# P times V of an attention kernel: the remainder's three products of 65 keys stacked into two

## The chip, the cores and the metric

The kernel runs on one core of one Trainium2 chip. The metric is the device time of one execution in microseconds (us), from the first to the last instruction of the slowest core; with one core, that is this core. Durations of single instructions come from one profiled execution.

## The reference

Two layers follow each other, each a cross attention and a feed-forward network, on 4 batches of 256 tokens of width 256, with 1601 context rows per batch. The change touches the attention of layer 0 alone: 16 heads of 128 in 4 groups that share keys and values, and the keys are the 1601 context rows followed by the 256 tokens themselves (causal).

```python
q = rope(rms_norm(x @ wq)); k = rope(rms_norm(x @ wk)); v = x @ wv
k_ctx = rms_norm(ctx @ wk_ctx); v_ctx = ctx @ wv_ctx
k_full, v_full = concat(k_ctx, k), concat(v_ctx, v)
x = x + (softmax(q k_full^T / sqrt(128) + causal) v_full) @ wo
# then: ternary FFN, linear attention on ctx, mixture of 8 experts (top 2)
```

1601 = 12 x 128 + 65, so the context makes 12 full tiles of keys and a remainder of 65 keys.

## The kernel before, in words

All matrix products are done in float16 with each float32 operand split in two, a high part (rounded) and a low part (what the rounding left): a product a b becomes a_h b_h + a_h b_l + a_l b_h, three matmuls. The splits are made by ScalarE (high) and VectorE (low), and for one stretch of columns by GpSimd (both).

Layer 0's attention is cut into 16 groups g (4 batches x 4 key/value heads) of 8 units u. A unit is one query head and one half of the tokens (lt = u % 2), 128 query rows. For each unit:

- `qk` (L1483) fills four PSUM banks with scores. The last bank holds the self keys and the remainder: `span(lt)` = 193 or 321 columns.
- VectorE takes the row maximum (L1903 to L1911); ScalarE makes `exp` into `pr` (columns 0 to 1023) and `pr_end` (the rest, 705 or 833 columns; L1688).
- The split into `ph` and `pl`: ScalarE and VectorE take `pr` (L1592, L1923); of `pr_end`, GpSimd makes all of `ph` and the last 193 or 321 columns of `pl` (`split_last`, L2156 and L2159), VectorE the first 512 columns of `pl` (L1923).
- SyncE turns `ph` and `pl` into `pT_h` and `pT_l` with one DMA transpose each (L1253, L1256), 14 or 15 tiles of 128 keys; columns past the remainder's 65 were set to zero once.
- `pv` (L1502) multiplies with the values: for each of 14 or 15 tiles, `pT_h` by `v_h` (L1510) and by `v_l` (L1511), and then `pT_l` by `v_h` (L1514). Column 128 of `v_h` is 1 and sums up the denominator. The tile of the remainder uses 65 of the 128 rows.

While a group runs its units, keys, queries and values of the next group are made from jobs in the same instruction streams (`JOBS_AT`, by unit): `piece` products on TensorE, squares and copies on ScalarE, norms and rotary embedding on GpSimd (`pieces`, L2128 to L2135; `rope`, L2143 to L2148; placed by `POOL_AT`), transposes of the finished keys on TensorE (`kq`: L1453, L1457, L1461), copies back, and DMA transposes of queries. `kq` 5, the first job of unit 4, needs the rotated self keys; `kq` 3, the last job of unit 5 ahead of `pv`, needs the norm of context pieces 8 and 9.

Every engine runs its stream in the order in which it is written, and waits for semaphores. GpSimd's order in a group is written by the loop below: for each unit u, first the split of unit u + 1, and then the items of `POOL_AT[u]`. So what GpSimd owes to the next group's keys stands behind the splits. `v_h` and `v_l` have two halves, by the parity of the group, so those of the next group are filled while this one's are read.

```python
POOL_AT = [["q00", "q01"], [(1,), "q10"], ["q11", (2, 3)], ["k", (4, 5)], [(6, 7), (8, 9)], [], [], [(0,)]]
for u in range(UNITS):
    ...
        split_last(g, u + 1)
    ...
    for e in items:
        rope(e, to) if isinstance(e, str) else pieces(e, to)
```

## Time and profile before

| | |
|---|---|
| three timed runs | 1247.07, 1247.98 (median), 1250.52 us |
| the profiled execution, its span | 1249.8 us |
| TensorE (PE) | busy 1150.7 us, 92% |
| TensorE's weight loads | busy 884.5 us, 71% |
| VectorE (DVE) | busy 1013.1 us, 81% |
| ScalarE (ACT) | busy 816.0 us, 65% |
| GpSimd (POOL) | busy 823.1 us, 66% |
| chain that ended last | PE 70%, DVE 12%, ACT 6%, POOL 5%, DMA 3% |
| L1510, L1511, L1514 (P times V) | 1856 matmuls each |

The span is that of the one profiled execution, from its first to its last instruction; no other time of it is given. It lies 1.8 us above the median of the three timed runs and inside their spread. Groups 0 to 15 fill the stretch from about 142 to 1056 us; before it lie the loads, layer 1's summary and the preparation of group 0, behind it the rest of both layers. A group takes about 57 us, a unit about 7.2 us. The busy shares are means over all of this. Busy time of matmuls is modelled, since they overlap; how fast TensorE goes is read from the distance between the starts of matmuls.

### The profile page before, as it was taken

How to read it: one execution, taken by the hardware profiler on the slowest of the kernel's cores; microseconds unless marked ns; L12 is line 12 of the kernel's file. 1: busy time of each engine (PE TensorE's matmuls, PEld its weight loads, DVE VectorE, ACT ScalarE, POOL GpSimd, SP SyncE). 2: the span in 40 equal slices, each digit the busy share in tenths (PEclk: the TensorE clock that was granted, in tenths of full speed). 3: DMA queues.
4: the chain of work that ended last, by engine and by line, in shares of the span. 5: the costliest groups of instructions: out<-in, count | busy, mean ns of one | idle time of the engine just before them, and what ended most of it. 6: DMA issues, size and time to landing. Idle time of an engine off the chain costs nothing.

```text
span 1249.8 us, 30134 instructions
## 1 busy us (share of the span) xinstructions
PE 1150.7 (92%) x11339; PEld 884.5 (71%) x11339; DVE 1013.1 (81%) x1950; ACT 816.0 (65%) x1897; POOL 823.1 (66%) x1004
## 2 busy tenths in 40 slices
PE   4988799999999999999999999999999987568898
PEld 3976477777778777777777787777777766336556
DVE  6676788988888888888888988889888887996752
ACT  4665577777767777777767677777777644347441
POOL 4884587786869596877869596868768632761132
PEclk9989899999999999999999999999999998789899
DMA  9990579778897778798788888777877999141043
GB/s 264 285 207 26 119 143 175 155 157 169 180 179 158 163 148 154 164 193 169 152 167 143 170 152 166 147 158 156 154 155 155 188 189 252 37 78 25 1 85 85
DMA packets 603889, 188.19 MB, mean 151 GB/s; under 512 B 581312, under 2 KB 596816, under 8 KB 603488
## 3 DMA queue, kind: packets, MB, share of 16 engines
q1 hardware_dynamic: 602720, 182.85, 71.1%
q0 software_dynamic: 1024, 3.42, 0.9%
q8 instruction: 90, 1.47, 0.5%
q14 instruction: 55, 0.45, 0.1%
HBM read 32.72 MB, written 8.26 MB: 33 GB/s over the span
## 4 chain that ended last, share of the span: by engine, by line
PE 70%; DVE 12%; ACT 6%; POOL 5%; DMA 3%; SPq 2%; issue 2%; ACTq 0%; POOLq 0%; DVEq 0%
PE PS L1342 15%; PE PS L1344 14%; PE PS L1343 14%; PE PS L1514 7%; PE PS L1510 6%; PE PS L1511 6%; DVE mx L1903 2%; DMA pT_l<-pl 2%; DVE pl L1923 2%; SPq L1203 1%; ACT pr L1688 1%; PE PS L1461 1%; PE PS L1470 1%; DMA rows_of_l<-ctx 1%; DVE wo_l L968 1%
## 5 line engine op out<-in xcount | busy, mean ns | idle before, releaser
L1903 DVE TENSOR_REDUCE mx<-PS 128x1 f32<-128x512 f32 (+2 forms) x512 | 295.9, 621 | 107.7 <-PE PS L1344 106.3
L1510 PE MATMUL PS<-v_h,pT_h 128*128 128x129 f16 (+1 forms) x1856 | 225.0, 221 | 2.0 <-DMA pT_h<-ph 1.3
L1511 PE MATMUL PS<-v_l,pT_h 128*128 128x128 f16 (+1 forms) x1856 | 224.9, 220 | 0.0
L2156 POOL CAST ph<-pr_end 128x705 f16<-128x705 f32 (+1 forms) x128 | 108.2, 846 | 164.3 <-ACT pr_end L1688 164.2
L1342 PE MATMUL PS<-kT_h,qT_h 128*128 128x512 f16 (+2 forms) x512 | 181.5, 355 | 15.9 <-ACT pr L1688 15.9
L1688 ACT ACTIVATE pr<-PS,nb 128x1024 f32<-128x1024 f32 x128 | 144.5, 1129 | 65.4 <-DVE nb L1911 65.4
L1510 PEld LDWEIGHTS PS<-v_h,pT_h 128*128 128x128 f16 (+1 forms) x1856 | 182.3, 98 | 6.0 <-DMA pT_h<-ph 2.9
L1511 PEld LDWEIGHTS PS<-v_l,pT_h 128*128 128x128 f16 (+1 forms) x1856 | 182.5, 98 | 2.5
L1344 PE MATMUL PS<-kT_h,qT_l 128*128 128x512 f16 (+2 forms) x512 | 180.6, 353 | 0.0
L1343 PE MATMUL PS<-kT_l,qT_h 128*128 128x512 f16 (+2 forms) x512 | 180.5, 353 | 0.0
L1923 DVE TENSOR_TENSOR pl<-pr,ph 128x1024 f16<-128x1024 f32 x128 | 174.9, 1366 | 0.0
L1658 ACT ACTIVATE sq<-PS 128x128 bf16<-128x128 f32 (+1 forms) x368 | 99.2, 284 | 111.7 <-PE PS L1344 111.4
L1514 PE MATMUL PS<-v_h,pT_l 128*128 128x129 f16 (+1 forms) x1856 | 130.4, 221 | 8.6 <-DMA pT_l<-pl 8.3
L1592 ACT ACTIVATE ph<-pr 128x1024 f16<-128x1024 f32 x128 | 137.3, 1072 | 0.0
L1514 PEld LDWEIGHTS PS<-v_h,pT_l 128*128 128x128 f16 (+1 forms) x1856 | 113.6, 98 | 10.1 <-DMA pT_l<-pl 9.9
L1688 ACT ACTIVATE pr_end<-PS,nb 128x705 f32<-128x705 f32 (+1 forms) x128 | 118.1, 923 | 3.7 <-DVE pl L1923 3.7
L1342 PE MATMUL PS<-wc_h,ctx 128*128 128x256 f16 (+1 forms) x416 | 113.7, 273 | 1.6 <-DVE v_l L1885 1.6
L1343 PE MATMUL PS<-wc_l,ctx 128*128 128x256 f16 (+1 forms) x416 | 113.6, 273 | 0.0
L1344 PE MATMUL PS<-wc_h,ctx 128*128 128x256 f16 (+1 forms) x416 | 113.6, 273 | 0.0
L1923 DVE TENSOR_TENSOR pl<-pr_end,ph 128x512 f16<-128x512 f32 x128 | 111.5, 871 | 0.7 <-issue 0.6
L2159 POOL TENSOR_TENSOR pl<-pr_end,ph 128x193 f16<-128x193 f32 (+1 forms) x128 | 96.4, 753 | 20.2 <-DMA pT_l<-pl 1.3
L2129 POOL TENSOR_TENSOR rs<-rs,mhalf 128x4 f32<-128x4 f32 (+1 forms) x97 | 101.2, 1043 | 7.6
(291 smaller groups left out, 2848.8 us busy)
## 6 DMA issues: line engine op xcount, KB each, us to landing
stage<-in_ctxT SPq DMA_DIRECT2D x8, 800.5 KB, 8.1
weights_kept<-relay SPq DMA_DIRECT2D x30, 128.0 KB, 2.2
ctx_kept<-ctx SPq DMA_DIRECT2D x4, 800.5 KB, 10.7
ctx<-ctx_kept SPq DMA_DIRECT2D x8, 400.2 KB, 4.1
relay<-in_w_lanes SPq DMA_DIRECT2D x14, 204.9 KB, 3.6
stage<-in_wq SPq DMA_DIRECT2D x4, 512.0 KB, 4.6
relay<-in_wo SPq DMA_DIRECT2D x4, 512.0 KB, 4.2
pT_h<-ph SPq DMA_TRANSPOSE x128, 3.9
```

What stands on the lines that cost most here:

```text
L1342: mm(o, ah, bh, start=start, stop=False)
L1343: mm(o, ah, bl, start=False, stop=False)
L1344: return mm(o, al, bh, start=False, stop=stop)
L1510: mm(PS[:, OB, 0:DH + 1], pT_h[0:rows, slot, t, :], v_h[0:rows, par, v, :], start=t == 0, stop=False)
L1511: mm(PS[:, OB, 0:DH], pT_h[0:rows, slot, t, :], v_l[0:rows, par, v, :], start=False, stop=False)
L1514: last = mm(PS[:, OB, 0:DH + 1], pT_l[0:rows, slot, t, :], v_h[0:rows, par, v, :], start=False, stop=t == len(tiles) - 1)
L1592: copy = lambda o, i, scale=1.0: act.activation(o, i, ACT.Copy, scale=scale)
L1688: act.activation(o, i, ACT.Exp, bias=nb[:, slot:slot + 1], scale=SCALE).then_inc(exp_done, 1)
L1903: dve.reduce_max(mx[:, c:c + 1], PS[:, c, 0:cols(u % LT, c)], AX_X).then_inc(mx_part, 1)
L1923: dve.tensor_tensor(pl[:, slot, at], src, ph[:, slot, at], ALU.subtract).then_inc(p_lo_made, 1)
L2129: last = pool.tensor_tensor(rs[:, 0:n], rs[:, 0:n], mhalf[:, 0:n], ALU.pow)
L2156: pool.tensor_copy(ph[:, slot, HALF:LAST + w], pr_end[:, 0:BANK + w]).then_inc(pool_hi, 1)
```

## The change

P times V of the remainder took three products of 65 rows each: high by high, high by low, low by high. After the change it takes two, whose rows are fuller:

- the first uses all 128 rows: rows 0 to 64 are `ph` of the 65 keys, against `v_h`; rows 65 to 127 are `ph` of the first 63 keys once more (`SPARE` = 63), against the `v_l` rows of these keys;
- the second uses 67 rows (`STACK`): rows 0 to 64 are `pl` of the 65 keys, against `v_h`; rows 65 and 66 are `ph` of the last two keys, against their `v_l` rows.

To make the P side, GpSimd's `split_last` writes two more pieces per unit, out of `pr_end`: 63 columns into `ph` behind the remainder (where zeros were), and 2 columns into `pl` behind it. The width of the DMA transposes stays. To make the V side, SyncE moves rows between partitions by three DMAs per group: `stack_low` (two DMAs, after unit 2 of the group before) and `stack_high` (one, after unit 4). `v_l` becomes one column wider, since its last tile now holds a copy of `v_h` with the column of ones. Semaphores `pool_hi` and `pool_lo` count two per unit; SyncE waits for both, VectorE's `p_lo` for the first alone, ScalarE's next `exp` into `pr_end` for both of `pool_lo`. TensorE waits once per group for the three moves. VectorE sets the column of ones anew at the start (a few memsets more, once).

```diff
+SPARE = P - CREM
+STACK = 2 * CREM - SPARE
...
-    return [(t, P) for t in range(SELF)] + [(SELF + j, P) for j in reversed(range(lt + 1))] + [(REM, CREM)]
+    return list(range(SELF)) + [SELF + j for j in reversed(range(lt + 1))]
...
-        v_l = sm("v_l", [P, 2, KT_N, DH], F16)
+        v_l = sm("v_l", [P, 2, KT_N, DH + 1], F16)
...
-                sp.wait_ge(pool_hi, n + 1)
+                sp.wait_ge(pool_hi, 2 * n + 2)
...
-                sp.wait_ge(pool_lo, n + 1)
+                sp.wait_ge(pool_lo, 2 * n + 2)
...
+            def stack_low(g):
+
+                par = g % 2
+                sp.wait_ge(vs_lo, v_done(PIECES.index("rem"), g))
+                sp.dma_start(v_h[CREM:P, par, REM, 0:DH], v_l[0:SPARE, par, REM, 0:DH]).then_inc(rem_moved, 16)
+                sp.dma_start(v_l[CREM:STACK, par, REM, 0:DH], v_l[SPARE:CREM, par, REM, 0:DH]).then_inc(rem_moved, 16)
+
+            def stack_high(g):
+                par = g % 2
+                sp.wait_ge(rem_moved, 48 * g + 32)
+                sp.dma_start(v_l[0:CREM, par, REM, :], v_h[0:CREM, par, REM, :]).then_inc(rem_moved, 16)
...
+                    if u == 2 and not last:
+                        stack_low(g + 1)
+                    if u == 4 and not last:
+                        stack_high(g + 1)
...
+            stack_low(0)
             for lt in range(LT):
                 turn_queries(lt, 0)
+            stack_high(0)
...
+                    pe.wait_ge(rem_moved, 48 * (g + 1))
                 wait(pe, o_done, n)
-                for t, (v, rows) in enumerate(tiles):
-                    mm(PS[:, OB, 0:DH + 1], pT_h[0:rows, slot, t, :], v_h[0:rows, par, v, :], start=t == 0, stop=False)
-                    mm(PS[:, OB, 0:DH], pT_h[0:rows, slot, t, :], v_l[0:rows, par, v, :], start=False, stop=False)
+                for t, v in enumerate(tiles):
+                    mm(PS[:, OB, 0:DH + 1], pT_h[:, slot, t, :], v_h[:, par, v, :], start=t == 0, stop=False)
+                    mm(PS[:, OB, 0:DH], pT_h[:, slot, t, :], v_l[:, par, v, 0:DH], start=False, stop=False)
+                t = len(tiles)
+                mm(PS[:, OB, 0:DH + 1], pT_h[:, slot, t, :], v_h[:, par, REM, :], start=False, stop=False)
                 pe.wait_ge(turned_lo[slot], 16 * (n // 2) + 16)
-                for t, (v, rows) in enumerate(tiles):
-                    last = mm(PS[:, OB, 0:DH + 1], pT_l[0:rows, slot, t, :], v_h[0:rows, par, v, :],
-                              start=False, stop=t == len(tiles) - 1)
-                last.then_inc(pv_done, 1)
+                for t, v in enumerate(tiles):
+                    mm(PS[:, OB, 0:DH + 1], pT_l[:, slot, t, :], v_h[:, par, v, :], start=False, stop=False)
+                t = len(tiles)
+                mm(PS[:, OB, 0:DH + 1], pT_l[0:STACK, slot, t, :], v_l[0:STACK, par, REM, :], start=False, stop=True)\
+                    .then_inc(pv_done, 1)
...
-                    wait(act, pool_lo, n)
+                    wait(act, pool_lo, 2 * n)
...
-                    dve.wait_ge(pool_hi, n + 1)
+                    dve.wait_ge(pool_hi, 2 * n + 1)
...
+                rem = BANK + w - CREM
                 pool.tensor_copy(ph[:, slot, HALF:LAST + w], pr_end[:, 0:BANK + w]).then_inc(pool_hi, 1)
+                pool.tensor_copy(ph[:, slot, LAST + w:LAST + w + SPARE], pr_end[:, rem:rem + SPARE]).then_inc(pool_hi, 1)
                 wait(pool, turned_lo[slot], 16 * (n // 2))
-                pool.wait_ge(pool_hi, n + 1)
+                pool.wait_ge(pool_hi, 2 * n + 2)
+                pool.tensor_copy(pl[:, slot, LAST + w:LAST + w + STACK - CREM], pr_end[:, rem + SPARE:BANK + w])\
+                    .then_inc(pool_lo, 1)
```

GpSimd's row in the middle of a group, with the split of unit 4 between the norm of pieces 2 and 3 (`kr`, 384 columns) and the rotary embedding of the self keys (`k` in `POOL_AT[3]`), reads before:

```order
L2135 TENSOR_TENSOR kr<-kr,rs 128x384 [waits pool_step]
L2156 CAST ph<-pr_end 128x705 [waits turned_hi0,exp_done]
L2159 TENSOR_TENSOR pl<-pr_end,ph 128x193 [waits pool_hi,turned_lo0]
L2143 TENSOR_TENSOR rot<-kr,tab 128x256 [waits rope_done,pc_norm]
L2144 TENSOR_TENSOR rot<-kr,tab 128x2x64 [waits pool_step]
L2147 TENSOR_TENSOR rot<-kr,tab 128x2x64
L2148 TENSOR_TENSOR kr<-rot 128x256 [waits pool_step]
```

The same place after the change:

```order
L2164 TENSOR_TENSOR kr<-kr,rs 128x384 [waits pool_step]
L2186 CAST ph<-pr_end 128x705 [waits turned_hi0,exp_done]
L2187 CAST ph<-pr_end 128x63
L2190 CAST pl<-pr_end 128x2 [waits pool_hi,turned_lo0]
L2192 TENSOR_TENSOR pl<-pr_end,ph 128x193
L2172 TENSOR_TENSOR rot<-kr,tab 128x256 [waits rope_done,pc_norm]
L2173 TENSOR_TENSOR rot<-kr,tab 128x2x64 [waits pool_step]
```

Two short casts stand in each split, and everything behind it on GpSimd has moved by two places per split.

SyncE's row around units 2 and 3 of a group, from the transposes of unit 2 to the first one of the next group's queries, reads before:

```order
L1253 DMA_TRANSPOSE pT_h<-ph 128x14x128 [waits pv_done,pool_hi,p_hi_made]
L1256 DMA_TRANSPOSE pT_l<-pl 128x14x128 [waits pool_lo,p_lo_made]
L1253 DMA_TRANSPOSE pT_h<-ph 128x15x128 [waits pv_done,pool_hi,p_hi_made]
L1256 DMA_TRANSPOSE pT_l<-pl 128x15x128 [waits pool_lo,p_lo_made]
L1262 DMA_TRANSPOSE qT_h<-qn_h 128x4x128 [waits q_lo]
```

After the change:

```order
L1257 DMA_TRANSPOSE pT_h<-ph 128x14x128 [waits pv_done,pool_hi,p_hi_made]
L1260 DMA_TRANSPOSE pT_l<-pl 128x14x128 [waits pool_lo,p_lo_made]
L1266 DMA v_h<-v_l 63x128 [waits vs_lo]
L1267 DMA v_l<-v_l 2x128
L1257 DMA_TRANSPOSE pT_h<-ph 128x15x128 [waits pv_done,pool_hi,p_hi_made]
L1260 DMA_TRANSPOSE pT_l<-pl 128x15x128 [waits pool_lo,p_lo_made]
L1278 DMA_TRANSPOSE qT_h<-qn_h 128x4x128 [waits q_lo]
```

The two moves of `stack_low` stand ahead of the transposes of unit 3; the move of `stack_high` stands in the same way ahead of those of unit 5.

## Rows read from the trace of the kernel before

**Rows 1.** The page: busy time of each engine.

```profile
PE 1150.7 (92%) x11339; PEld 884.5 (71%) x11339; DVE 1013.1 (81%) x1950; ACT 816.0 (65%) x1897; POOL 823.1 (66%) x1004
```

**Rows 2.** Waits of TensorE, 250 to 995 us: total us, times, longest us.

```profile
PE PS L1342 <- ACT pr L1688: 8.4, 13, 0.7
PE PS L1514 <- DMA pT_l<-pl: 0.6, 2, 0.4
PE PS L1457 <- POOL kr L2148: 0.5, 1, 0.5
```

**Rows 3.** Timeline of TensorE, P times V of one unit: start us, us.

```profile
602.75 0.22 PE L1510 MATMUL PS<-v_h,pT_h 128*128 128x129 f16 x1
...
604.27 0.22 PE L1511 MATMUL PS<-v_l,pT_h 65*128 65x128 f16 x1
```

**Rows 4.** Windows: one dense stretch of GpSimd in group 8 (us, busy per engine).

```profile
599.37:638.20 38.83, 38.14 (x397) 29.73 (x396) 33.02 (x65) 30.05 (x85) 35.91 (x46) 1.00 0.81 154
```

**Rows 5.** Timeline of GpSimd in that stretch: start us, us, [idle before].

```profile
599.37 0.88 POOL L2156 CAST ph<-pr_end 128x833 f16<-128x833 f32 x1 [1.60 <-ACT pr_end L1688]
...
626.21 1.06 POOL L2148 TENSOR_TENSOR kr<-rot 128x256 f32<-128x256 f32 x1
...
637.21 1.04 POOL L2135 TENSOR_TENSOR kr<-kr,rs 128x512 f32<-128x512 f32 x1
638.20 0.78 POOL L2156 CAST ph<-pr_end 128x705 f16<-128x705 f32 x1
```

**Rows 6.** Timeline of TensorE, transposes of the finished keys, group 8.

```profile
628.45 0.39 PE L1457 MATMUL PS<-ident,kr 128*128 128x128 f32 x2
...
634.70 0.60 PE L1461 MATMUL PS<-ident,kr 128*128 128x128 f32 x4
638.41 1.04 PE L1461 MATMUL PS<-ident,kr 128*128 128x128 f32 x8
```

**Rows 7.** The same two engines at the end of the stretch, group 14.

```profile
980.34 1.04 POOL L2135 TENSOR_TENSOR kr<-kr,rs 128x512 f32<-128x512 f32 x1
981.54 1.04 PE L1461 MATMUL PS<-ident,kr 128*128 128x128 f32 x8
```

**Rows 8.** The same in group 4, and in group 0.

```profile
407.81 1.04 POOL L2135 TENSOR_TENSOR kr<-kr,rs 128x512 f32<-128x512 f32 x1
410.19 1.04 PE L1461 MATMUL PS<-ident,kr 128*128 128x128 f32 x8
167.19 1.32 POOL L2156 CAST ph<-pr_end 128x705 f16<-128x705 f32 x1 [1.33 <-ACT pr_end L1688]
183.71 0.63 PE L1461 MATMUL PS<-ident,kr 128*128 128x128 f32 x4 [0.66 <-POOL kr L2135]
```

**Rows 9.** GpSimd by line and shape: count, busy us, mean ns.

```profile
L2128 POOL TENSOR_TENSOR rs<-ss,eps_rms 128x4 f32<-128x4 f32 x80 | 39.8, 497 | 47.6 <-ACT qr L1592 39.8 <-DVE kr L2046 3.0 <-DVE qr L2046 2.7
L2105 POOL CAST f_h<-f_s 65x256 f16<-65x256 f32 x4 | 1.6, 391 | 2.9 <-DVE f_s L1835 2.9
```

**Rows 10.** Lines L2156 and L987 of GpSimd: ns min/median/max.

```profile
L2156 POOL CAST ph<-pr_end x128: 770/880/1320, 136.6 to 1041.8; 128x705 f16<-128x705 f32 x64, 128x833 f16<-128x833 f32 x64
L987 POOL TENSOR_TENSOR shift<-mv,rstd x12: 196/197/217, 1046.0 to 1191.6; 128x2 f32<-128x2 f32 x12
```

**Rows 11.** Timeline of VectorE and GpSimd at one moment of the stretch.

```profile
603.49 1.68 DVE L1923 TENSOR_TENSOR pl<-pr,ph 128x1024 f16<-128x1024 f32 x1
...
604.23 1.52 POOL L2143 TENSOR_TENSOR rot<-qr,tab 128x256 f32<-128x256 f32 x1
```

**Rows 12.** Timeline of SyncE's issues, units 2 and 3 of group 8.

```profile
612.85 1.54 SPq L1256 DMA_TRANSPOSE pT_l<-pl  x1
616.05 1.52 SPq L1253 DMA_TRANSPOSE pT_h<-ph  x1
```

**Rows 13.** SyncE's plain copies, and waits of TensorE from 1000 to 1070 us.

```profile
593.22 1.07 SPq L1282 DMA_DIRECT2D weights_kept<-relay  x2
...
PE PS L1514 <- DMA pT_l<-pl: 5.1, 3, 2.2
```

More of the change, by code:

```diff
@@ L391, in build @@
         rows_in = [sem(f"rows_in{i}") for i in range(SLOTS)]
+        rem_moved = sem("rem_moved")
         pc_mm, pc_copy, pc_norm = (sem(f"pc_{n}") for n in ("mm", "copy", "norm"))
@@ L1871, in _ @@
             for par in range(2):
-                dve.memset(v_h[:, par, :, DH:DH + 1], 1.0)
+                dve.memset(v_h[:, par, 0:REM, DH:DH + 1], 1.0)
+                dve.memset(v_l[:, par, REM, DH:DH + 1], 0.0)
+                link(dve.memset(v_h[:, par, REM, DH:DH + 1], 0.0))
+                dve.memset(v_h[0:CREM, par, REM, DH:DH + 1], 1.0)
             for lt in range(LT):
@@ L1884, in piece_lo @@
                     v = PS[0:rows, bank, 0:n * 2 * DH].rearrange("p (t d) -> p t d", d=2 * DH)[:, :, DH:]
-                    dve.scalar_tensor_tensor(v_l[0:rows, par, t:t + n, :], v, 1 / WS, v_h[0:rows, par, t:t + n, 0:DH],
+                    dve.scalar_tensor_tensor(v_l[0:rows, par, t:t + n, 0:DH], v, 1 / WS, v_h[0:rows, par, t:t + n, 0:DH],
                                              ALU.mult, ALU.subtract).then_inc(vs_lo, 1)
```

## The prediction

> **What bounds the kernel now.** I read the busy times first: TensorE is busy 92% of the span, and GpSimd, whose work grows, 66% [rows 1]. Then what TensorE waits for in the steady middle, 250 to 995 us: 9.5 us in 745 in all, nearly all of it for ScalarE's exp, 0.6 us for the transposes of P [rows 2]. So TensorE sets the pace there, by its own instructions. Then how fast it goes: P times V of a unit runs from 602.75 to 604.27 us with 28 matmuls, 27 steps of 0.056 us [rows 3]; the rows of the remainder, with 65 of 128 rows, keep that step. A matmul taken away is worth 0.056 us if nothing else is late.
>
> That last condition is the question, and the mean of 66% does not answer it. GpSimd's work in a group is lumped: dense from the split of unit 1 to the norm of pieces 8 and 9, and loose behind it. In group 8 the stretch lasts from 599.37 to 638.20, and GpSimd is busy for 35.91 of these 38.83 us in 46 instructions [rows 4]; the 2.92 us between are handoffs of 0.06 us each, and its timeline shows idle time only ahead of the first [rows 5]. What it owes to TensorE comes at the end of this queue. The rotated self keys are ready at 626.21 + 1.06 = 627.27 us and TensorE takes them at 628.45: slack 1.18 us. The last norm is ready at 637.21 + 1.04 = 638.25; the transposes that need it are the last four of eight from 638.41, and four take 1.04 - 0.60 = 0.44 us, so they start at 638.85: slack 0.60 us [rows 5, 6]. Group 14 gives the same: 981.38 against 981.98, 0.60 us [rows 7]; 13 of the 15 groups that prepare a next one keep this pattern. The other two are group 4 (408.85 against 410.63, slack 1.78) and group 0, where TensorE already waited 0.66 us for this very norm [rows 8]. GpSimd is a second bound, about half a microsecond behind the first.
>
> **The change part by part.** The base is the profiled execution of 1249.8 us, 1.8 us above the median of 1247.98; I add the difference to the median.
>
> *Removed:* one matmul in each of 128 units, 128 x 0.056 = 7.2 us of TensorE, 0.45 us per group. One more column in the last matmul is nothing against the 129 it has.
>
> *Added on GpSimd:* two casts per unit, of 63 and of 2 columns, ahead of all that comes later in its row. A cast of 705 columns takes 0.770 us undisturbed [rows 10], one of 256 columns 0.391 [rows 9]; that is 0.84 ns per column and 0.175 us fixed. So 63 columns cost 0.228 and 2 columns 0.177, together 0.40 us per unit. From below: two fixed parts, 0.35 us; nothing less, as the smallest instruction that the trace shows here, two columns wide, takes 0.196 us [rows 10]. From above: operations of four columns in this very stretch average 0.497 us [rows 9], which makes 0.99 us a unit. I take 0.40, as the casts follow a cast that is mostly undisturbed (of all 128 the median is 0.880 for both widths together) and resemble it in kind. The wait for `pool_hi` was there before and moves to the second cast.
>
> Ahead of the self keys stand the splits of units 1 to 4, so they come 4 x 0.40 = 1.6 us later; slack is 1.18, less about 5 x 0.056 that TensorE is early, so TensorE waits there some 0.7 us. Ahead of the last norm stand five splits: 2.0 us later than now against the start of the stretch. Nothing in the stretch is idle to absorb it. The start of the stretch itself hangs on ScalarE's exp of unit 1, and this on TensorE's scores, which follow the late transposes; between them TensorE is only two units' matmuls faster, 0.11 us. So the period of a group grows by 2.0 - 0.60 (measured slack) - 0.11 = 1.3 us, where it would have shrunk by 0.45. In 13 groups: +16.5 us. Group 4: 2.0 - 1.78 - 0.11, about 0. Group 0: its 1.33 us of idle time ahead of the split at 167.19 [rows 8] takes up the casts of units 1 to 3, those of two later splits remain, +0.7. The last group prepares nothing: TensorE saves 0.28 us in the five units that do not wait for `pT_l` [rows 13]. Sum: 16.5 + 0 + 0.7 - 0.3 = +17 us, to **1265 us**.
>
> *The shared path of VectorE and GpSimd.* A rotary step of GpSimd that started at 604.23, while VectorE subtracted two SBUF operands until 605.17, ended at 605.75 after 1.52 us [rows 11]: 0.58 us behind VectorE; it seems to have stood still until VectorE was through, which makes up to 0.94 us of the 1.52 a stall. Shifted by 0.4 to 2 us, GpSimd's row meets VectorE at other places. I count no change on the mean and one such meeting, 0.9 us, more or less per stretch as bounds: 13 x 0.9 = 12 us. The Trainium skill says it more strictly (SBUF — State Buffer, section "Who interferes with whom"): the port pair that VectorE and GpSimd share is an exclusive lock. By this rule each short cast can be held for a whole VectorE instruction however little it moves, which is the third rival below; the row above agrees with the lock, none shows how often a cast of two columns would meet it.
>
> *Later consumers of the splits.* SyncE's transpose of `ph` waits for the second cast, that of `pl` for VectorE's half, which is later. TensorE hardly waits for either now, 0.6 us in 745 [rows 2], and when it is held up by the norms they gain on it. VectorE's `p_lo` in units 5 and 6 will wait for the delayed `ph`; TensorE, late by as much, hides that. I cost this at nothing; without that cover it would be at most the same delay again, once per group.
>
> *Added on SyncE:* three small copies per group. Two plain copies are issued in 1.07 us [rows 13]. `stack_low` stands after `pT_l` of unit 2, issued until 614.39, ahead of `pT_h` of unit 3, issued at 616.05 [rows 12]: 1.66 us free, and GpSimd's part of that `ph` will be later still. Behind the waiting copy are only these transposes; its own wait, for VectorE's split of the remainder's values, is ended by the instruction that VectorE runs right after `p_lo`. `stack_high` needs one issue, after unit 4. TensorE needs the rows at the next group's start, three units later, some 20 us. Nothing, with 1 us per group (15 us) if the cover is gone. The memsets are once, some tenths of a microsecond.
>
> **The rivals.**
>
> *TensorE keeps the lead: faster.* If the casts cost GpSimd next to nothing, or if it loses less time to VectorE than before, the norms come in time and the matmuls are gained: less 7.2 us, plus the share of the last group's three waiting units, 1241 us. It decides at 0.60 us per stretch of five splits, 0.12 us a split. For it: 92% against 66%. Against: two instructions cannot take 0.12 us where the shortest takes 0.196.
>
> *Partly hidden: no change.* 0.12 to 0.22 us of net delay per split, by a favourable meeting with VectorE (0.9 us back per stretch leaves 1.1 us, +0.4 us per group): 1246 to 1253 us.
>
> *Each short cast meets the lock: much slower.* 0.497 us each as the four-column operations [rows 9], 5 x 0.99 = 5.0 us per stretch, +4.3 us per group, 15 groups: 1309 us. Against: those stand behind VectorE's subtractions, the casts mostly ahead of them.
>
> *SyncE's moves hold the transposes.* If a copy's landing, not only its issue, delayed the transposes behind it, unit 4 or 5 would make TensorE wait for `pT_h`, about 1 us per group on a kernel that otherwise gains 7: 1241 + 15 = 1256 us. It decides when the 1.66 us of cover [rows 12] are used up. Against: copies of similar kind stand there now and TensorE does not wait.
>
> **How the numbers follow.** The forecast has 0.69, the faster rival 0.09, the partly hidden one 0.11, the lock 0.06, SyncE 0.05. A measurement of this kernel tells 0.3%, 3.7 us, from no change: faster is below 1244.2, slower above 1251.7. Faster 0.10; same 0.10, as a part of the partly hidden case is slower; slower 0.80. The forecast's own range comes from 0.35 us a unit and 0.9 us given back (+0.1 us per group, about 1250) to 0.40 and 0.9 lost (+2.2 us, about 1277). I take 1250 to 1282; the top reaches a little toward the lock, the bottom into the partly hidden case.
>
> **What would show it.** Right: TensorE's waits name GpSimd's `kr` at the transposes of the keys (L1457, L1461 in the old numbering) with 1.5 to 2 us per group, some 20 to 28 us in all; GpSimd's share of the chain rises from 5% to over a third; the casts of 63 and 2 columns average 0.2 to 0.25 us; the period of a group grows from (981.38 - 638.25) / 6 = 57.2 us [rows 5, 7] to 58.5; P times V shows 42.5 matmuls a unit instead of 3 x 1856 / 128 = 43.5 at the same step. Wrong: no waits for `kr`, or casts far from 0.2 us, or a dense stretch that stays at 38.8 us; a new wait for `pT_h` in units 3 or 5 would speak for SyncE.

## The result and the profile after

The changed kernel takes **1264.5 us** (median of 4 runs, 1260.2 to 1267.7) against 1249.3 (4 runs, 1247.1 to 1254.2): ratio 1.0113, interval 1.009 to 1.0135. That is 1.1% slower, within a microsecond of the forecast. Its profiled execution took 1260.2 us, with a span of 1258.4.

First the page of the changed kernel, with the lines that answer to [rows 1], the DMA queue and the chain:

```profile
PE 1139.7 (91%) x11211; PEld 874.2 (69%) x11211; DVE 1005.8 (80%) x1956; ACT 814.8 (65%) x1897; POOL 873.5 (69%) x1260
...
q1 hardware_dynamic: 605184, 183.38, 76.2%
...
POOL 37%; PE 31%; DVE 15%; ACT 7%; issue 5%; DMA 3%; SPq 2%; POOLq 0%; ACTq 0%; DVEq 0%
```

The same lines of the kernel before:

```profile
q1 hardware_dynamic: 602720, 182.85, 71.1%
...
PE 70%; DVE 12%; ACT 6%; POOL 5%; DMA 3%; SPq 2%; issue 2%; ACTq 0%; POOLq 0%; DVEq 0%
```

TensorE does 128 matmuls less and is busy 11 us less, and has lost the chain to GpSimd, 5% to 37%. GpSimd's mean rose by only 3 points. One line moved that no step of the prediction spoke of: the DMA queue is busy 76.2% instead of 71.1%, with 0.3% more bytes.

Where TensorE waits in the steady middle, 250 to 1000 us (total, times, longest), against [rows 2]:

```profile
PE PS L1479 <- POOL kr L2177: 14.3, 13, 1.2
PE PS L1364 <- ACT pr L1714: 9.5, 13, 0.7
PE PS L1539 <- DMA pT_l<-pl: 1.3, 2, 0.7
```

L1479 is the transpose of the self keys (kq5). Once per group TensorE now stands there for GpSimd's k rope. Three moments of GpSimd's timeline (start us, us): the start of unit 1's split in groups 1 and 14, and the dense stretch of group 8, against [rows 5]:

```profile
194.70 1.28 POOL L2186 CAST ph<-pr_end 128x833 f16<-128x833 f32 x1 [0.55 <-ACT pr_end L1714]
...
601.82 0.88 POOL L2186 CAST ph<-pr_end 128x833 f16<-128x833 f32 x1 [1.60 <-ACT pr_end L1714]
602.64 0.23 POOL L2187 CAST ph<-pr_end 128x63 f16<-128x63 f32 x1
603.01 0.19 POOL L2190 CAST pl<-pr_end 128x2 f16<-128x2 f32 x1
...
630.96 0.72 POOL L2177 TENSOR_TENSOR kr<-rot 128x256 f32<-128x256 f32 x1
...
640.94 1.04 POOL L2164 TENSOR_TENSOR kr<-kr,rs 128x512 f32<-128x512 f32 x1
...
950.40 0.88 POOL L2186 CAST ph<-pr_end 128x833 f16<-128x833 f32 x1 [1.60 <-ACT pr_end L1714]
```

The same split of the kernel before, groups 1 and 14:

```profile
199.22 1.28 POOL L2156 CAST ph<-pr_end 128x833 f16<-128x833 f32 x1 [0.55 <-ACT pr_end L1688]
...
942.65 0.88 POOL L2156 CAST ph<-pr_end 128x833 f16<-128x833 f32 x1 [1.60 <-ACT pr_end L1688]
```

A group took (942.65 - 199.22) / 13 = 57.19 us and takes (950.40 - 194.70) / 13 = 58.13: +0.94. This "mean period of groups 1 to 13" is the measure of all experiments below, because the parts around the groups differ by some 5 us from one execution to the next. Where a difference of a few tenths is at stake, it reads finer than the medians. TensorE's granted clock has a part in those 5 us. From 60 to 140 us, ahead of the groups (columns as in [rows 4]: granted clock, DMA share and GB/s come last), the kernel before was granted 0.91:

```profile
60.00:140.00 80.00, 66.24 (x498) 51.63 (x495) 55.29 (x103) 45.78 (x122) 45.19 (x50) 0.91 0.52 111
```

and the changed kernel 1.00:

```profile
60.00:140.00 80.00, 63.93 (x530) 50.61 (x527) 61.84 (x118) 50.94 (x135) 52.53 (x59) 1.00 0.56 114
```

The window of that dense stretch (length, then busy time of PE, PEld, DVE, ACT, POOL; granted clock, DMA share, GB/s), against [rows 4]:

```profile
601.82:642.02 40.20, 38.48 (x397) 29.91 (x396) 34.03 (x65) 30.26 (x85) 37.34 (x56) 1.00 0.89 152
```

The five splits hold ten instructions more. This window reaches 0.1 us into the next split, the one of [rows 4] does not; from the start of the first split to the end of the last norm it is 38.88 us before and 40.16 after, +1.3. And TensorE at the two transposes, against [rows 6]:

```profile
631.83 0.41 PE L1479 MATMUL PS<-ident,kr 128*128 128x128 f32 x2 [0.98 <-POOL kr L2177]
...
641.81 1.04 PE L1483 MATMUL PS<-ident,kr 128*128 128x128 f32 x8
```

It waits 0.98 us at kq5 (1.16 to 1.19 in most groups), and at the last norm it does not wait: the norm ends at 641.98, its four transposes start at 642.25, slack 0.27 us instead of 0.60. At kq5 it starts 0.14 to 0.15 us behind the end of the k rope in every group, although it has waited for it. So a slack of 0.15 us is the handoff itself, and none is left there.

### The profile page after: what moved, and what is told of

It is laid out like the page before. It is cut to its first block, busy times and chain, and to the rows that moved or that the text cites. A ratio compares the mean times of both kernels' runs of the same rounds, so it can differ in the third digit from the quotient of the medians.

```text
span 1258.4 us, 30203 instructions
## 1 busy us (share of the span) xinstructions
PE 1139.7 (91%) x11211; PEld 874.2 (69%) x11211; DVE 1005.8 (80%) x1956; ACT 814.8 (65%) x1897; POOL 873.5 (69%) x1260
## 3 DMA queue, kind: packets, MB, share of 16 engines
q1 hardware_dynamic: 605184, 183.38, 76.2%
q8 instruction: 89, 1.46, 0.5%
## 4 chain that ended last, share of the span: by engine, by line
POOL 37%; PE 31%; DVE 15%; ACT 7%; issue 5%; DMA 3%; SPq 2%; POOLq 0%; ACTq 0%; DVEq 0%
PE PS L1364 7%; PE PS L1366 7%; PE PS L1365 6%; POOL rot L2172 5%; POOL qr L2177 5%; POOL rot L2173 4%; DVE mx L1932 4%; POOL rot L2176 4%; POOL ph L2186 4%; POOL pl L2192 3%; POOL rs L2158 3%; DVE pl L1952 2%; POOL qr L2164 2%; PE PS L1539 2%; PE PS L1533 2%
## 5 line engine op out<-in xcount | busy, mean ns | idle before, releaser
L1533 PE MATMUL PS<-v_h,pT_h 128*128 128x129 f16 x1728 | 210.9, 221 | 1.6 <-DMA pT_h<-ph 0.9
L1534 PE MATMUL PS<-v_l,pT_h 128*128 128x128 f16 x1728 | 210.9, 220 | 0.0
L1533 PEld LDWEIGHTS PS<-v_h,pT_h 128*128 128x128 f16 x1728 | 168.6, 98 | 5.3 <-DMA pT_h<-ph 2.2
L1534 PEld LDWEIGHTS PS<-v_l,pT_h 128*128 128x128 f16 x1728 | 169.1, 98 | 2.5
L1952 DVE TENSOR_TENSOR pl<-pr,ph 128x1024 f16<-128x1024 f32 x128 | 164.1, 1282 | 0.0
L1539 PE MATMUL PS<-v_h,pT_l 128*128 128x129 f16 x1728 | 122.3, 221 | 10.1 <-DMA pT_l<-pl 10.1
L1539 PEld LDWEIGHTS PS<-v_h,pT_l 128*128 128x128 f16 x1728 | 105.9, 98 | 12.4 <-DMA pT_l<-pl 12.3
L2158 POOL TENSOR_TENSOR rs<-rs,mhalf 128x4 f32<-128x4 f32 (+1 forms) x97 | 96.5, 995 | 7.6
L1618 ACT ACTIVATE o_s<-PS,rden 128x128 f32<-128x128 f32 x128 | 49.2, 385 | 81.0 <-DVE rden L1973 80.9
```

The source lines that it names most:

```text
L1533: mm(PS[:, OB, 0:DH + 1], pT_h[:, slot, t, :], v_h[:, par, v, :], start=t == 0, stop=False)
L1534: mm(PS[:, OB, 0:DH], pT_h[:, slot, t, :], v_l[:, par, v, 0:DH], start=False, stop=False)
L1539: mm(PS[:, OB, 0:DH + 1], pT_l[:, slot, t, :], v_h[:, par, v, :], start=False, stop=False)
L1618: copy = lambda o, i, scale=1.0: act.activation(o, i, ACT.Copy, scale=scale)
L1952: dve.tensor_tensor(pl[:, slot, at], src, ph[:, slot, at], ALU.subtract).then_inc(p_lo_made, 1)
L2158: last = pool.tensor_tensor(rs[:, 0:n], rs[:, 0:n], mhalf[:, 0:n], ALU.pow)
```

## The experiments

All were timed in five rounds beside the kernel before. Results side by side (ratio to before with its interval; mean period of groups 1 to 13, us; TensorE's waits for `kr` and for `pT_l`, us, from 250 to 1000):

```
kernel              ratio                    period  kr    pT_l
before              1                        57.19    0.5   0.6
the change          1.0113 [1.009, 1.0135]   58.13   14.3   1.3
e2_casts_only       1.0176 [1.0155, 1.0198]  58.31   13.2   0.5
e3_casts_twice      1.04   [1.0378, 1.0423]  60.33   27.5   1.1
e1_no_casts         1.0032 [1.0014, 1.0051]  57.10    0.6   6.0
e4_act_dve          1.005  [1.0033, 1.0066]  57.41    3.4   8.0
f1_before_64        1.0025 [1.0008, 1.0041]  57.41    0.5   6.2
f2_aligned          1.0136 [1.0111, 1.0162]  58.26   14.4   2.5
f3_al_act_dve       1.0044 [1.0022, 1.0065]  57.41    2.4   7.6
f4_al_no_casts      1.0011 [0.9994, 1.0028]  57.21    0.6   7.5
g1_at_256           1.0117 [1.0094, 1.0141]  58.07   15.3   0.3
g2_256_no_casts     0.9978 [0.9962, 0.9995]  56.98    0.6   0.4
g3_256_act_dve      1.0021 [1.0003, 1.004]   57.20    3.6   2.2
g6_256_keys         1.0071 [1.0044, 1.0097]  57.85   10.2   0.9
```

### Which part costs: the casts or the rest

**e2_casts_only**: the kernel before with the two casts, all 43.5 matmuls.

```
                 rem = BANK + w - CREM
                 pool.tensor_copy(ph[:, slot, HALF:LAST + w], pr_end[:, 0:BANK + w]).then_inc(pool_hi, 1)
+                pool.tensor_copy(ph[:, slot, LAST + w:LAST + w + SPARE], pr_end[:, rem:rem + SPARE]).then_inc(pool_hi, 1)
...
+                pool.tensor_copy(pl[:, slot, LAST + w:LAST + w + STACK - CREM], pr_end[:, rem + SPARE:BANK + w])\
+                    .then_inc(pool_lo, 1)
```

> The kernel before with the two short GpSimd casts alone (they write into columns that nothing reads as keys); all 43.5 matmuls a unit stay, and no DMA moves. If GpSimd's queue sets the period, TensorE's eight matmuls per group are worth nothing there except the two between the last norm and the next exp: period 58.1 to 58.2 us, time 1264 to 1268 us, close to the changed kernel. If costs and gains simply add: 7 us above the changed kernel, 1271 to 1273 us, period 58.5 us. If the casts are harmless: 1249 us.

Measured: 1272.1 us against 1248.7, period 58.31, TensorE's waits from 250 to 1000:

```profile
PE PS L1460 <- POOL kr L2151: 13.2, 13, 1.1
```

The casts alone make the whole loss and the whole wait: +1.12 us a group. The time is nearer the additive rival, but the period lies only 0.18 above the changed kernel's, so under GpSimd's lead the matmuls still give 0.18 us a group. Part of the rest of the time stands in group 0: there TensorE waited 3.61 us for the k rope, its granted clock fell to the lower of its two levels, 1.2 GHz, for 6.8 us, and the group took 61.2 us in the profile against 58.8 in that of the changed kernel.

**e1_no_casts**: the changed kernel without the two casts (the remainder's products read the zeros that were set once, so `ph` times `v_l` of the remainder is left out); moves and stacked matmuls stay.

```
-                pool.tensor_copy(ph[:, slot, LAST + w:LAST + w + SPARE], pr_end[:, rem:rem + SPARE]).then_inc(pool_hi, 1)
...
-                pool.tensor_copy(pl[:, slot, LAST + w:LAST + w + STACK - CREM], pr_end[:, rem + SPARE:BANK + w])\
-                    .then_inc(pool_lo, 1)
```

> The changed kernel without the two short GpSimd casts; the moves of value rows by SyncE and the stacked matmuls stay. The products of P's high part with the low part of the remainder's values are left out thereby (their P columns stay zero). If GpSimd's casts are what makes the change slower: TensorE does not wait for kr any more, the period of a group falls from 58.0 to about 56.7 us (57.1 before, less 8 x 0.056), and the time is 1241 to 1244 us beside 1249 of the kernel before, ratio 0.993 to 0.996. If the moves by DMA or the fuller matmuls cost it: the period stays above 57.5 us and the time above 1255 us.

Measured: 1252.4 us against 1248.7, slightly slower than before where a gain was expected. In the place of the gain stands a new wait, none of it GpSimd's:

```profile
PE PS L1364 <- ACT pr L1714: 7.2, 11, 0.7
PE PS L1539 <- DMA pT_l<-pl: 6.0, 9, 2.0
```

So the casts are not all that the change brought. The transposes of P are late.

**e3_casts_twice**: two further casts in each unit, of 59 and of 2 columns, into columns that no product uses.

```
+                end = LAST + w + STACK - CREM
+                pool.tensor_copy(pl[:, slot, end + 2:LAST + w + SPARE], pr_end[:, rem + 2:rem + SPARE - 2])
+                pool.tensor_copy(pl[:, slot, end:end + 2], pr_end[:, rem:rem + 2])
```

> The changed kernel with the two short casts made twice in each split (59 and 2 columns more, into columns that no product uses). If GpSimd's queue sets the pace, each microsecond there is one of the period: 5 x 0.40 = 2.0 us more per group at most, 1.5 if VectorE's and GpSimd's meetings give back a quarter as they did at first: period 59.5 to 60.0 us, time 1286 to 1295 us, and TensorE waits for kr both ahead of the self keys and ahead of the last norm. If something else sets the period: less than 0.5 us per group, below 1272 us.

Measured: 1300.7 us, period 60.33, 2.2 above the changed kernel, waits:

```profile
PE PS L1479 <- POOL kr L2177: 23.8, 12, 2.3
...
PE PS L1483 <- POOL kr L2164: 3.7, 5, 0.7
```

The second pair costs 2.2 us a group where the first cost 1.12, but not all of it is GpSimd's. The last norm ends only 1.5 us later (41.7 against 40.2 us behind the start of the stretch, medians), and in 8 of the 13 groups TensorE then comes more than 1 us after it. In just these groups its granted clock fell, for 3.4 us, behind its wait at kq5. Of the group that begins at 626 us, the transpose at kq5 and the windows around the fall:

```profile
656.63 0.41 PE L1479 MATMUL PS<-ident,kr 128*128 128x128 f32 x2 [2.02 <-POOL kr L2177]
```

```profile
657.60:661.00 3.40, 3.40 (x13) 1.65 (x12) 2.10 (x4) 0.00 (x0) 3.12 (x8) 0.51 0.38 79
661.00:664.00 3.00, 3.00 (x46) 2.88 (x44) 2.93 (x7) 1.61 (x8) 2.78 (x4) 1.00 1.13 166
```

0.51 is the 1.2 GHz level: at it the matmuls of 512 columns start 0.43 us apart instead of 0.22. The eight groups with a fall take 60.6 us on the mean, the five without one 59.9, within the 59.5 to 60.0 that was expected. So the second pair costs about 1.8 us by GpSimd's row, and 0.7 us more where the clock fell. With the slack used up, nearly all of five pairs of 0.42 us, 2.1 us, reaches the period.

**e4_act_dve**: the 63 columns on ScalarE behind its own `p_hi`, the 2 columns on VectorE ahead of `p_lo`'s first half; GpSimd's row is that of before.

```
                 copy(ph[:, slot, 0:HALF], pr[:, slot, :]).then_inc(p_hi_made, 1)
+                act.wait_ge(exp_done, 2 * n + 2)
+                copy(ph[:, slot, at:at + SPARE], pr_end[:, rem:rem + SPARE]).then_inc(p_hi_made, 1)
...
+                    dve.tensor_copy(pl[:, slot, to:to + STACK - CREM], pr_end[:, rem + SPARE:rem + CREM]).then_inc(p_lo_made, 1)
```

> The changed kernel with the same copies on other engines: the 63 columns on ScalarE, behind its own high part, and the 2 columns on VectorE, ahead of its low part of pr_end. GpSimd's row is that of the kernel before. If GpSimd was the cost and the others have room: no waits for kr, period 56.7 to 57.0 us, 1242 to 1247 us. If the loss moves along with the copies (ScalarE's 0.24 us more per unit delays the exp that TensorE already waits for, 0.7 us once per group): period 57.2 to 57.8 us, 1250 to 1258 us, with the wait of L1342's line for exp grown beyond 1 us per group.

Measured: 1255.4 us, period 57.41. Most of the loss is gone with the casts off GpSimd, but again TensorE waits 8.0 us for `pT_l`.

### Why the transposes are late: the address

Versions with the wider `v_l` land `pT_h` and `pT_l` 4.5 to 4.6 and 4.2 to 4.3 us after issue (medians), the kernel before 3.9 and 3.6, e2 3.8 and 3.6. The widening shifts everything declared behind `v_l` by 64 bytes per partition: `ph`, `pl`, `pT_h`, `pT_l` started at multiples of 256 bytes and now start at odd multiples of 64. (In the program as it is built `ph` starts at byte 190208 of a partition before, 743 x 256, and at 190272 after. The first two expectations below call the old place a multiple of 128, which it is too.)

**f1_before_64**: the kernel before, and nothing but

```
         v_l = sm("v_l", [P, 2, KT_N, DH], F16)
+        gap = sm("gap", [P, 16], F32)
```

> The kernel before with 64 unused bytes per partition declared behind v_l, and nothing else: no copies, no moves, all 43.5 matmuls of a unit. ph, pl, pT_h and pT_l start 64 bytes further on (multiples of 128 become odd multiples of 64), where the wider v_l puts them in the changed kernel. Question: why the DMA transposes take 4.3 to 4.5 us from issue to landing in the changed kernel and in it without its copies, against 3.6 to 3.9 in the kernel before. Theory of the address: packets of 256 bytes take a mean of about 23 ns instead of 20.8 (some 79% of them 18 ns instead of 94%), pT_h lands in about 4.5 us at the median, pT_l in 4.3, TensorE's waits for pT_l rise to 3 to 5 us between 250 and 1000, and the time is 1251 to 1256. Rival, that the three small moves of value rows or SyncE's later issues slow them: nothing changes, 3.9 and 3.6 us, 94% at 18 ns, time within 0.2% of before.

Measured: 1253.2 us against 1250.8, period 57.41, landing 4.6 and 4.2 us, waits for `pT_l` 6.2. Windows from 250 to 995 us (columns as above; the last but one is the DMA share), of the kernel before:

```profile
250.00:995.00 745.00, 735.21 (x7825) 577.57 (x7823) 639.18 (x1212) 540.71 (x1380) 558.95 (x705) 1.00 0.81 162
```

and of f1_before_64:

```profile
250.00:995.00 745.00, 732.65 (x7808) 576.14 (x7807) 637.19 (x1210) 537.67 (x1369) 556.01 (x703) 1.00 0.90 161
```

The same bytes keep the DMA engines busy 90% instead of 81% of the time. An unused gap of 64 bytes does all that the rival ascribed to the moves. The Trainium skill has a rule for it (DMA: Bandwidth & Descriptors, section "How a descriptor splits into AXI transactions"): a transaction, the piece in which a transfer moves its data, must start at a multiple of 256 bytes, so a row of 256 bytes that starts elsewhere needs two. The runs agree with it in direction: off such a multiple the same packets took longer on the mean (table below). But most of them, 78 to 80%, still took the short 18 ns.

**f2_aligned**: the changed kernel with `mx` and `mr` declared ahead of `ph`, a shift of 128 in all.

```
+        mx = sm("mx", [P, CHUNKS], F32)
+        mr = sm("mr", [P, 1], F32)
         ph = sm("ph", [P, 2, KEYS], F16)
```

> The changed kernel, whole, with the two small tensors mx and mr declared ahead of ph instead of behind pT_l, which puts ph, pl, pT_h and pT_l at multiples of 128 bytes again; the program is otherwise the same. Theory of the address: 94% of the 256-byte packets at 18 ns, transposes back to 3.9 and 3.6 us, no waits of TensorE for pT_l beyond those of the kernel before; as the changed kernel's groups are held by GpSimd's k rope (1.2 us each), the time comes down only by those waits, 1 to 4 us: 1260 to 1264. Theory of the moves: packets and time as in the changed kernel, about 1264.

Measured: 1266.3 us, landing 4.5 and 4.2, DMA share 0.87 as in the changed kernel. Multiples of 128 do not do; the expectation named the wrong step. **f3_al_act_dve** and **f4_al_no_casts** had the same placement and so say nothing on good addresses. They repeat e4 and e1.

```
 f3: f2's declarations + e4's copies        f4: f2's declarations + e1's missing casts
```

> As f2_aligned, and the 63 columns of p_hi are copied by ScalarE behind its own p_hi copy and the 2 columns by VectorE ahead of p_lo's first half; GpSimd's row is the one of the kernel before. The same copies with the unaligned tensors took 1255.4, with 6.4 us of waits for pT_l and groups of 59.3, 57.9 and 58.5 us among ones of 57.0. Theory of the address: those waits go, all groups 56.9 to 57.1, time 1246 to 1250, even with the kernel before or slightly under it. Theory that ScalarE's and VectorE's copies make the waits (p_lo later by some 0.15 us): the waits stay, 1253 to 1256.

> As f2_aligned but without the two GpSimd copies (the remainder's products then read old columns, part of P is left out of P times V): the moves and the two stacked matmuls alone. The same without the alignment took 1252.4 with 3.9 us of waits for pT_l. Theory: with the transposes back at 3.6 to 3.9 us the groups are 56.6 to 56.9 and the time 1243 to 1247, so that the removed matmuls do bring what is left of 7.2 us after GpSimd's k rope, which has no slack at kq5. Rival, that the matmuls bring nothing because GpSimd holds every group: 1248 to 1250.

Measured: 1255.4 and 1252.3 us, waits for `pT_l` 7.6 and 7.5 us, periods 57.41 and 57.21. Both missed their expectations (1246 to 1250, and 1243 to 1247) with the placement that these rested on.

**g1_at_256**: the changed kernel, placed so that all four start at multiples of 256 bytes.

```
-        v_l = sm("v_l", [P, 2, KT_N, DH + 1], F16)
+        v_lm = sm("v_lm", [P, 2, KT_N * DH + 1], F16)
+        v_l = v_lm[:, :, 0:KT_N * DH].rearrange("p s (t d) -> p s t d", d=DH)
+        v_end = v_lm[:, :, REM * DH:REM * DH + DH + 1]
...
-        pr_end = sm("pr_end", [P, BANK + span(1)], F32)
...
         pT_l = sm("pT_l", [P, 2, KT_N, P], F16)
+        pr_end = sm("pr_end", [P, BANK + span(1)], F32)
```

> The changed kernel, whole, with its tensors placed so that ph, pl, pT_h and pT_l start at multiples of 256 bytes, as in the kernel before: v_l gets the extra column at the end of its row alone instead of in every tile (32 bytes more instead of 64), and pr_end is declared behind pT_l. Odd multiples of 64 (the changed kernel, and the kernel before with 64 bytes ahead) and odd multiples of 128 both had 79% of the 256-byte packets at 18 ns. Theory, a multiple of 256 is what the fast packets want: 94% at 18 ns, transposes 3.9 and 3.6 us, no waits of TensorE for pT_l beyond before's; GpSimd's k rope still holds each group by 1.2 us, so 1258 to 1263. Rival, that the address has nothing to do with it in this kernel and the moves slow the transposes too: 4.5 and 4.3 us, 1264 to 1266.

Measured: 1264.9 us, period 58.07; landing 4.2 and 3.6 us. Window of the same stretch:

```profile
250.00:995.00 745.00, 719.67 (x7603) 563.38 (x7601) 619.01 (x1191) 533.65 (x1371) 589.51 (x902) 1.00 0.80 159
```

`pT_l` lands as fast as before, with all three moves in place. The median of `pT_h` stays at 4.2, where 3.9 was expected, but that does not come from the moves: the `pT_h` behind them land after 3.6 us (unit 3) and 3.7 (unit 5) at the median, against 3.6 and 3.9 before. The records of the 256-byte packets from 250 to 900 us say it most plainly:

```
                      at 18 ns   mean of one
before                94.5%      20.8 ns
f1_before_64          80.2%
the change            78.9%      22.9 ns
f2_aligned            78.4%
g1_at_256             94.2%
g2_256_no_casts       94.3%
```

But the time did not come down as expected (1258 to 1263): the changed kernel's groups stand at GpSimd's k rope anyway, so a late transpose costs nearly nothing there, 0.06 us a group.

**g2_256_no_casts**: g1 without the casts (part of P left out as in e1).

> As g1_at_256, without the two GpSimd copies (the remainder's products read old columns, part of P is left out of P times V): moves and stacked matmuls alone with undisturbed transposes. With slowed ones this took 1252.3 to 1252.4, with groups of 59.2, 57.8, 57.1 and 57.5 us among ones of 56.8 to 56.9. Theory: all groups 56.8 to 57.1, time 1245 to 1248, 0.2 to 0.4% under the kernel before; that, some 0.2 us in a group out of 0.45, is what the matmuls are worth. Rival, that the moves hold something themselves: above 1249.

Measured: 1247.6 us against 1250.3, period 56.98. As expected: 0.22% faster, the interval just off 1. This is what the removed matmuls bring without the casts and with fast transposes: 0.21 us a group, not 0.45. The diff to g1 is that of e1.

**g3_256_act_dve**: g1 with e4's copies; all of P times V is computed.

> As g1_at_256, with the 63 columns copied by ScalarE and the 2 by VectorE, GpSimd's row as before (this computes all of P times V). With slowed transposes 1255.4. Theory of the address: typical groups stay at 57.0, the long ones (59.3, 57.9, 58.5) fall to 57.0 to 57.4, time 1247 to 1250, no difference from before. Rival, that the copies make p_lo and the row behind it late by themselves: the long groups stay over 57.7 and the time is over 1252.

Measured: 1253.5 us against 1250.3, period 57.20. Half of each: the group of 59.3 us fell to 57.9 and that of 58.5 to 57.1, but three still take 57.7 to 57.9, and in most groups TensorE waits 0.2 us for the k rope. The two copies here, by line and shape (busy us, mean ns):

```profile
L1955 DVE CAST pl<-pr_end 128x2 f16<-128x2 f32 x128 | 36.3, 283 | 2.2 <-POOL ph L2194 2.2
...
L1620 ACT ACTIVATE ph<-pr_end 128x63 f16<-128x63 f32 x128 | 34.5, 270 | 0.0
```

They are no cheaper than on GpSimd, only less in the way. The period equals that of before, the median is 0.2% above it. None of the versions that compute all of P times V beats the kernel before.

### Which consumer of GpSimd's row binds

**g6_256_keys**: g1 with GpSimd's row in another order.

```
-POOL_AT = [["q00", "q01"], [(1,), "q10"], ["q11", (2, 3)], ["k", (4, 5)], [(6, 7), (8, 9)], [], [], [(0,)]]
+POOL_AT = [["q00", "q01"], [(1,), "q10"], [(2, 3), "k"], [(4, 5), "q11"], [(6, 7), (8, 9)], [], [], [(0,)]]
```

> The changed kernel, whole, with tensors at multiples of 256 bytes as in g1_at_256, and GpSimd's row in another order: the self keys' norm and the k rope stand ahead of the second q rope (q11) instead of behind it, which goes behind the norm of pieces 4 and 5. The amount of GpSimd work ahead of the last norm of a group is the same. In g1_at_256 TensorE waits 1.16 to 1.24 us for the k rope at kq5 and 0 at kq3, where it comes 0.27 to 0.30 us behind the last norm; groups 57.99 and 58.08. Theory, the whole row ahead of the last norm is what binds: without the wait at kq5 TensorE arrives 1.2 us earlier at kq3 and waits there 0.9; a group gains 0.3 us only, 57.7 to 57.8, time 1259 to 1262. Rival, the k rope alone binds: waits nearly gone, groups 56.8 to 57.1, time 1248 to 1252. A third way: q11, three microseconds later, is late for ScalarE's qn_h, and ScalarE's waits appear; groups over 58.

Measured: 1258.4 us against 1249.2, typical groups 57.67 and 57.72. TensorE's waits from 250 to 1000, first of g1_at_256:

```profile
PE PS L1481 <- POOL kr L2179: 15.3, 13, 1.2
```

and of g6_256_keys, with its transposes of the keys in group 8:

```profile
PE PS L1485 <- POOL kr L2166: 10.2, 12, 0.9
```

```profile
632.83 0.39 PE L1481 MATMUL PS<-ident,kr 128*128 128x128 f32 x2
...
642.78 0.60 PE L1485 MATMUL PS<-ident,kr 128*128 128x128 f32 x4
644.30 0.63 PE L1485 MATMUL PS<-ident,kr 128*128 128x128 f32 x4 [0.92 <-POOL kr L2166]
```

The k rope now ends 4.6 us ahead of L1481, and the wait has moved to L1485, the last norm, 0.8 to 0.9 us as foretold. The time came out just under the 1259 to 1262 that went with it. The whole row binds, and the order decides where TensorE pays: 0.35 us lie between the two orders in the typical group, 0.22 on the mean of groups 1 to 13.

## Why the prediction was right, and where it was not

**The second bound.** Right. It saw that GpSimd at 66% was half a microsecond behind TensorE in one stretch of the group, that the casts stand in that stretch, and that TensorE would wait for `kr`. e2 shows that the casts alone bring the waits and all of the loss; g2, without them, is the only version that is faster.

**Price of the casts.** Right undisturbed: lines L2187 and L2190 (min/median/max ns) gave

```profile
L2187 POOL CAST ph<-pr_end x128: 229/235/1227, 131.7 to 1051.1; 128x63 f16<-128x63 f32 x128
```

```profile
L2190 POOL CAST pl<-pr_end x128: 187/188/701, 132.0 to 1051.5; 128x2 f16<-128x2 f32 x128
```

against 228 and 177 worked out. The means, 250 and 295 ns, are higher: 32 of the 128 casts of two columns took 0.46 to 0.70 us, 17 of them while VectorE made a subtraction. All of them lie outside the dense stretches of groups 1 to 14, whose ten casts take 2.10 to 2.13 us in all. The mean of the second lies outside the 0.2 to 0.25 us that the prediction named.

**The stretch grows by 2.0 us.** Mis-sized: 38.77 to 40.23 us in the median group, to the end of the last norm, +1.46, and +1.62 with the casts alone. Five pairs of 0.42 are 2.1, so 0.5 to 0.65 us came back; the prediction's bound of ±0.9 us for other meetings with VectorE held it.

**Slack of 0.60 us at the last norm is used up, and TensorE waits 0.7 us at kq5 and the rest at the norm.** This step failed. The wait at kq5 is 1.17 us, there is none at the norm, and 0.27 to 0.30 us of the slack there stay unused. In group 8 the k rope came 1.96 us later instead of 1.6, and TensorE, held at kq5, also comes later to the norm. Part of the 0.60 was never to be had: 0.15 us is the handoff. The terms as measured: stretch +1.46, less 0.32 of slack used, less 0.16 by which the part behind the norm became shorter (three matmuls of 0.056 us would be 0.17), is +0.98 in the typical group and +0.94 on the mean, where the prediction had 2.0 - 0.60 - 0.11 = 1.3. All in all TensorE waited for `kr` 14.3 us in the middle, not 20 to 28. g6 shows both consumers as the prediction imagined them, in an order in which only the second one binds.

**The matmuls.** The step of 0.056 us held, but the gain that the faster rival drew from it, 0.45 us a group, is not there: g2 gains 0.21. In g2 the self keys' slack at kq5 is 0.15 us, with GpSimd's row the same as before, where it was 1.18 [rows 5, 6]. Its timelines, GpSimd first, then VectorE and TensorE, in group 8:

```profile
624.04 1.66 POOL L2179 TENSOR_TENSOR kr<-rot 128x256 f32<-128x256 f32 x1
```

```profile
623.90 1.21 DVE L1954 TENSOR_TENSOR pl<-pr,ph 128x1024 f16<-128x1024 f32 x1
```

```profile
625.85 0.41 PE L1481 MATMUL PS<-ident,kr 128*128 128x128 f32 x2
```

The rope's last step took 1.66 us here against 0.72 undisturbed in the changed kernel; it started inside VectorE's subtraction and ended 0.59 us behind it, as the step of [rows 11] did by 0.58. Before, the same step took 1.06 us [rows 5], and it too ended 0.59 us behind a subtraction of VectorE, a shorter one from 625.69 to 626.68. The Trainium skill has this as a rule (SBUF — State Buffer, section "Who interferes with whom"): an instruction of VectorE with both inputs in SBUF shuts out GpSimd's reads. These rows agree with it. With the slack gone TensorE is held at kq5 without an idle gap on record: in e1 and g2 it started the first transpose there 0.24 and 0.26 us behind its last matmul, at the median, instead of 0.06. That is about 0.19 of the missing 0.24 us. That the meeting is what took the slack is read from the two timelines; no run of its own moved it away with the casts gone.

**Group 4 and group 0.** Group 4 was put at 0: its period went from 57.59 to 57.99, +0.4. Group 0 was put at +0.7: 57.21 to 58.82, +1.6. Both missed upward. In group 0 the clock stood at 1.2 GHz for 3.4 us in the kernel before and not in the changed one, so its +1.6 is rather too little. Groups 1 to 13 gave 12.3 us and group 0 1.6, 13.9 in all, where the forecast had 12 x 1.27 + 0.7 = 15.9 for the same groups. So the total came close partly by luck, as errors cancelled: 0.3 us a group too much, group 4 and group 0 too little. The medians lie 15.3 us apart, against a forecast of 17, from a base that was put 1.3 us lower than it was measured this time. The two profiles' spans are only 8.6 us apart, since the part ahead of the groups was 6 us shorter in the changed one: the split of unit 1 in group 0 started at 135.9 instead of 142.0 us, with a granted clock of 1.00 instead of 0.91 from 60 to 140 us.

**Transposes and SyncE: nothing.** Half right. SyncE's moves cost nothing that shows: in g2 they are all there with the packets as fast as before. But the same edit widened `v_l`, and the 64 bytes slowed the transposes by 0.6 to 0.7 us at the median (f1), which the prediction had costed at nothing without naming it. In the changed kernel this hides behind the k rope (0.06 us a group); where TensorE leads it is worth 0.22 us a group (f1), as much as the matmuls. That is why e1 lost the gain.

**The rivals.** TensorE's lead fell: even with the casts gone the gain is 2.6 us, not 7.2. The lock at each short cast fell: the casts were 0.19 to 0.24 us at the median, though a quarter of those of two columns were slower. Of "partly hidden" there was more than a chance of 0.11 suggests: VectorE did give back 0.5 to 0.65 us a stretch, of the 0.9 that it needed. SyncE's moves fell with g1 and g2.

## What to carry to other kernels

Find the engine that is second, and read its slack at every consumer inside its densest stretch, not from its mean; then put what the change adds against the smallest slack, and remember that the first wait on the path feeds the slack of the next. A matmul taken away from the leading engine brings only what the second engine's slack allows.

When a tensor is widened, list what is declared behind it. Here 64 bytes cost 0.25%, as much as the edit could have won, and a kernel whose DMA transposes keep the DMA engines busy for 80% of the time should have their rows start at multiples of 256 bytes.

Look at the granted clock before a change of cost is read as a straight line: in e3 a longer wait of TensorE was followed by 3.4 us at half the clock, and the time grew by more than GpSimd's row did.

## What the runs showed of the hardware

- DMA transposes from SBUF to SBUF with rows of 256 bytes: starting at multiples of 256 bytes, 94% of the packets took 18 ns and `pT_l` landed after 3.6 us; at odd multiples of 64 or of 128, 78 to 80% and 4.2 to 4.3 us. Source and destination were moved together; which of them matters was not tried, nor were other offsets.
- A GpSimd instruction that met VectorE's subtraction ended 0.58 to 0.59 us behind it, in three places: [rows 11], the rope's last step before, and the same step in g2.
- Where TensorE waited for a GpSimd result, it started 0.14 to 0.15 us behind the end of GpSimd's instruction.
- In e3, after TensorE had idled 2.02 us at kq5, its granted clock was 0.51 for 3.4 us, and its matmuls of 512 columns came every 0.43 instead of 0.22 us.
- Copying 63 columns took 0.235 us on GpSimd at the median, and 2 columns 0.188.
- SyncE's small copies of value rows took 0.64 to 1.22 us each to issue (medians 0.99, 0.64 and 0.88), where [rows 13] had given 1.07 us for two plain copies, and nothing waited for them.
